# A first stage rearranged: one batch element's weight sum leaves TensorE for ScalarE and GpSimd, loads are reordered, buffers realigned

**Profile.** The page is one execution under the profiler, slowest core; times in us unless marked ns, Lnnn a source line. Parts: engine busy times, 40 slices in busy tenths (PEclk is TensorE's granted clock), DMA queues, the critical chain, the costliest instruction groups (busy, mean ns, idle before and its releaser), DMA issues.

```text
span 473.0 us, 6388 instructions
## 1 busy us (share of the span) xinstructions
PE 457.4 (97%) x2056; PEld 376.1 (80%) x2056; DVE 365.1 (77%) x465; ACT 326.3 (69%) x622; POOL 297.8 (63%) x294
## 2 busy tenths in 40 slices
PE   5899999999999999999999999999999999998995
PEld 4687888888888888888888888888888888785874
DVE  2797766888887776667868888877768787899876
ACT  5448467777787667766677777776667767887652
POOL 0068575776767766667766668676675676669710
PEclk9999999999999999999999999999999999999999
DMA  6950030075310654004022040120400000000043
GB/s 139 357 195 2 0 103 31 1 185 84 90 45 0 172 94 108 30 2 134 0 63 71 2 133 2 47 87 1 133 1 0 1 1 1 1 0 1 1 77 103
DMA packets 58641, 29.54 MB, mean 62 GB/s; under 512 B 40560, under 2 KB 52464, under 8 KB 58608
## 3 DMA queue, kind: packets, MB, share of 16 engines
q1 hardware_dynamic: 58064, 28.60, 22.5%
q10 hardware_dynamic: 544, 0.52, 0.3%
HBM read 27.02 MB, written 2.10 MB: 62 GB/s over the span
## 4 chain that ended last, share of the span: by engine, by line
PE 89%; DVE 5%; DMA 1%; ACT 1%; issue 1%; SPq 1%; DVEq 0%
PE bank L798 21%; PE bank L732 18%; PE bank L738 18%; PE bank L734 18%; PE bank L801 10%; PE bank L700 2%; DMA l_nat<-in_L_cond_weight_dram 1%; DVE g_f L1018 1%; PE bank L680 1%; DVE h_lo L1025 1%; DVE w_nat L888 1%; SPq L260 1%; DVE t_lo L976 1%; PE bank L811 0%; ACT t_hi L476 0%
## 5 line engine op out<-in xcount | busy, mean ns | idle before, releaser
L738 PE MATMUL bank<-t_lo,gu_hi 128*128 128x512 f32 x392 | 152.9, 390 | 0.6 <-DVE t_lo L976 0.4
L732 PE MATMUL bank<-t_hi,gu_hi 128*128 128x512 f32 x392 | 153.1, 391 | 0.3 <-ACT u_f L521 0.3
L734 PE MATMUL bank<-t_hi,gu_lo 128*128 128x512 f32 x392 | 152.6, 389 | 0.0
L1025 DVE TENSOR_TENSOR h_lo<-g_f,h_hi 128x512 fp32r<-128x512 f32 x112 | 114.4, 1021 | 36.0 <-ACT h_hi L547 35.9
L547 ACT ACTIVATE h_hi<-g_f 128x512 fp32r<-128x512 f32 x112 | 70.4, 630 | 45.6 <-DVE g_f L1013 34.7
L798 PE MATMUL bank<-h_hi,dn_lo 128*128 128x512 f32 x224 | 87.8, 392 | 2.4 <-DVE h_lo L1025 2.4
L402 POOL TENSOR_TENSOR gu_lo<-s_f,gu_hi 128x512 fp32r<-128x512 f32 x56 | 73.7, 1317 | 24.8 <-ACT gu_hi L502 24.8
L738 PEld LDWEIGHTS bank<-t_lo,gu_hi 128*128 128x128 f32 x392 | 73.6, 188 | 17.2 <-DVE t_lo L976 1.3
L798 PE MATMUL bank<-h_hi,dn_hi 128*128 128x512 f32 x224 | 87.2, 389 | 0.0
L732 PEld LDWEIGHTS bank<-t_hi,gu_hi 128*128 128x128 f32 x392 | 73.6, 188 | 16.4 <-ACT u_f L521 0.8
L734 PEld LDWEIGHTS bank<-t_hi,gu_lo 128*128 128x128 f32 x392 | 73.6, 188 | 15.1
(11 more groups left out here) (108 smaller groups left out, 591.4 us busy)
## 6 DMA issues: line engine op xcount, KB each, us to landing
raw_gu<-n_L_cond_skill_gate_dram SPq DMA_DIRECT2D x8, 512.0 KB, 4.1
raw_gu<-in_L_cond_skill_up_dram SPq DMA_DIRECT2D x8, 512.0 KB, 5.5
raw_dn<-n_L_cond_skill_down_dram SPq DMA_DIRECT2D x8, 512.0 KB, 6.4
l_nat<-in_L_cond_weight_dram SPq DMA_DIRECT2D x4, 512.0 KB, 6.2
x_nat<-in_x_dram SPq DMA_DIRECT2D x4, 512.0 KB, 9.8
raw_gu<-_L_cond_shared_gate_dram SPq DMA_DIRECT2D x4, 512.0 KB, 5.4
raw_gu<-in_L_cond_shared_up_dram SPq DMA_DIRECT2D x4, 512.0 KB, 6.2
raw_dn<-_L_cond_shared_down_dram SPq DMA_DIRECT2D x4, 512.0 KB, 7.1
```

The lines of the kernel that those rows point to most:

```text
L732: nc.tensor.matmul(bank[:, :], gu_hi[:, n % 2, a, w, :], t_hi[b][:, t, :], start=start, stop=False, skip_group_check=True)
L734: nc.tensor.matmul(bank[:, :], gu_lo[:, n % 2, a, w, :], t_hi[b][:, t, :], start=False, stop=False, skip_group_check=True)
L738: nc.tensor.matmul(bank[:, :], gu_hi[:, n % 2, a, w, :], t_lo[b][:, t, :], start=False, stop=True, skip_group_check=True).then_inc(made, 1)
L1025: nc.vector.tensor_tensor(h_lo[:, t, :], g_f[:, t, :], h_hi[:, t, :].bitcast(F32), ALU.subtract).then_inc(hlo_ok, 1)
```

**Old kernel.**

- time, median of 3 runs: 474.82 us (474.80 to 474.93)
- profiled execution, its time / its span: 474.92 / 473.0 us
- busy: TensorE / its weight loads / VectorE / ScalarE / GpSimd: 457.4 / 376.1 / 365.1 / 326.3 / 297.8 us
- TensorE busy in 0 to 60 us / 60 to 390 us / 390 to 473 us: 51.16 / 330.0 / 76.28 us
- granted TensorE clock: 1.00 in every slice
- first x transposes start: 18.15 us
- first mixed product starts: 20.85 us
- first gate product starts: 30.95 us
- first down product starts: 54.15 us

**Reference program.**

```python
# layer 0: base weight plus a mixture of 8 LoRA pairs of rank 16
out  = einsum('btc,oc->bto', x, W_base) + b_base
h    = einsum('btc,erc->bter', x, As)
x = x + out + einsum('bter,eor,be->bto', h, Bs, cond) * 2.0
# layer 1: masked mixture of 8 weights
w_bot = einsum('bg,got->bot', cond, weight * mask)
x = x + einsum('bnt,bot->bno', x, w_bot) + bias
# layer 2: shared gated MLP plus the top 2 of 8 experts, gelu, inner size 1024
# layer 3: the argmax expert's gated MLP, silu, inner size 512
```

**Change tried.**

- Element 1's weight sum: ScalarE scales each weight (`scale_l1`), GpSimd adds the eight up, and TensorE only transposes the sum (`w1t`). The scaled identities and the 32 products per element-1 sum are gone. Mask and identity are now put on after the transposes, by VectorE, for both elements (`w1_mask`).
- Element 0's sum stays on VectorE, but its running total lies in a PSUM bank.
- Eleven identity products stand at the very top of TensorE's work.
- The identity is added to W0 by products; for element 0 the base weight is too (`w0_base`), and ScalarE copies the result out.
- The per-row LoRA scale is made from the replicated condition and a mask that GpSimd makes, in place of the two element-wise loads. The two `lora_b` loads go to ScalarE's queue. The layer-1 weights come in eight loads in place of four; the first shared gate and up weights come in two halves, and element 1's x ahead of the second half.
- TensorE's order: x transposes of the second chunk come after the first half of the applying product of chunk 0; the opening products of two banks go.
- Two pads put the large buffers at multiples of 512 bytes.

```diff
+        head_pad = sb("head_pad", [P, 96])
-        pad = sb("pad", [P, 8])
+        pad = sb("pad", [P, 56])
...
-            load_l1(0)
-            for k in range(KD):
-                sp.dma_start(bs_nat[:, k, :, :], lora_b[:, k * P:(k + 1) * P, :].rearrange("e p r -> p e r")
-                             ).then_inc(s_bs, 16)
-            load_l1(1)
-            with nc.allow_non_contiguous_dma(reason="columns"):
-                for b in range(B):
-                    sp.dma_start(cond_er[:, b:b + 1], bass.AP(cond.tensor, b * G, [[1, G], [0, R], [1, 1]])
-                                 ).then_inc(s_er, 16)
-            sp.dma_start(as_nat[:, :], lora_a.rearrange("e r c -> (e r) c")).then_inc(s_as, 16)
-            load_l1(2)
-            load_l1(3)
+            for g in range(G):
+                if g == 2:
+                    sp.dma_start(as_nat[:, :], lora_a.rearrange("e r c -> (e r) c")).then_inc(s_as, 16)
+                load_l1(g)
             sp.dma_start(mask_nat[:, :, :], l1_mask.rearrange("(k p) d -> p k d", p=P)).then_inc(s_mask, 16)
             sp.dma_start(wb[:, :, :], w_base.rearrange("(k p) d -> p k d", p=P)).then_inc(s_wb, 16)
             load_x(0, 0)
-            load_x(0, 1)
...
+            load_x(0, 1)
+            load_shared_gu(0, slice(0, QW // 2), s_rgu[0])
+            load_x(1, 0)
+            load_x(1, 1)
+            load_shared_gu(0, slice(QW // 2, QW), s_rgu0b)
+            load_shared_dn(0)
+            load_shared(1)
...
+            for g in range(1, G):
+                pool.wait_ge(w1_part, g + 1)
+                if g == 1:
+                    first = w1_part_f(0)
+                else:
+                    pool.wait_ge(w1_sum[1], g - 1)
+                    first = w1_nat1
+                nc.gpsimd.tensor_tensor(w1_nat1, first, w1_part_f(g), ALU.add).then_inc(w1_sum[1], 1)
...
-            for g in range(G):
-                nc.scalar.activation(diag[:, g, :], ident[:, :], ACT.Copy, scale=cond_r[:, 1, g:g + 1]
-                                     ).then_inc(diag_ok, 1)
+            for k in range(KD):
+                act.dma_start(bs_nat[:, k, :, :], lora_b[:, k * P:(k + 1) * P, :].rearrange("e p r -> p e r")
+                              ).then_inc(s_bs, 16)
+            def scale_l1(g):
+                act.wait_ge(s_l1[g], 16)
+                if g >= 4:
+                    act.wait_ge(w1_sum[1], max(1, g - 4))
+                nc.scalar.activation(w1_part_f(g), l1_nat[:, g, :, :].rearrange("p k d -> p (k d)"), ACT.Copy,
+                                     scale=cond_r[:, 1, g:g + 1]).then_inc(w1_part, 1)
...
             act.wait_ge(maskt_tp, 1)
-            nc.scalar.activation(mask_t[:, :, :].rearrange("p k d -> p (k d)"), banks[4][:, :], ACT.Copy
+            nc.scalar.activation(mask_t[:, :, :].rearrange("p k d -> p (k d)"), banks[6][:, :], ACT.Copy
                                  ).then_inc(maskt_ok, 1)
+            act.wait_ge(w0_mm, 1)
+            nc.scalar.activation(w0i[:, :, 0, :], w0_bank(0)[:, :].rearrange("p (k d) -> p k d", k=KD), ACT.Copy
+                                 ).then_inc(w0_ok, 1)
+            scale_l1(7)
...
+            for i in range(11):
+                nc.tensor.matmul(banks[0][:, 0:P], ident[:, :], ident[:, :], start=True, stop=True,
+                                 skip_group_check=True)
...
-            for g in range(4):
-                w1_sum(g)
...
-            xt(0, 0)
-            pe.wait_ge(w1n_ok, KD)
-            pe.wait_ge(maskt_ok, 1)
-            for k in range(KD):
-                for o in range(KD):
-                    mm = nc.tensor.transpose(banks[4][:, k * D + o * P:k * D + (o + 1) * P],
-                                             w1_nat[:, o, k * P:(k + 1) * P], ident[:, :])
-            mm.then_inc(w1t_tp, 1)
-            pe.wait_ge(w0_ok, KD * B)
-            xt(0, 1)
-            pe.wait_ge(s_b0, 16)
-            pe.wait_ge(w1_ok, 1)
-            m_product(0)
-            for g in range(6, G):
-                w1_sum(g)
-            for c in range(CH):
-                x2(0, c)
+            pe.wait_ge(s_mask, 16)
+            for k in range(KD):
+                for o in range(KD):
+                    mm = nc.tensor.transpose(banks[6][:, k * D + o * P:k * D + (o + 1) * P],
+                                             mask_nat[:, o, k * P:(k + 1) * P], ident[:, :])
+            mm.then_inc(maskt_tp, 1)
+            w1t(0)
+            w0_base()
+            xt(0, 0)
+            pe.wait_ge(w0_ok, 1)
+            m_product(0)
+            pe.wait_ge(s_b0, 16)
+            be(0)
+            x2(0, 0, 0)
+            w1t(1)
+            pe.wait_ge(w0_ok1, KD)
+            xt(0, 1)
+            x2(0, 0, 1)
+            x2(0, 1, 0)
+            x2(0, 1, 1)
...
             pe.wait_ge(mlo_ok, 1)
-            pe.wait_ge(w1_masked, KD)
-            open_bank(b_ps[0])
             m1(0)
-            pe.wait_ge(w1b_ok, KD)
             pe.wait_ge(be_ok, 1)
             m_product(1)
+            be(1)
             pe.wait_ge(m1_cp, 1)
             m2(0)
-            m6(0)
             pe.wait_ge(x2_f, 2)
             xt(1, 0)
+            m6(0)
+            pe.wait_ge(x2_f, 4)
+            xt(1, 1)
             m7(0)
```

More of the change, by code:

```diff
@@ L146, in cond_residual_stack @@
         tp_ps = banks[6:8]
-        s_cond, s_er, s_bs, s_as, s_wb, s_mask, s_b0, s_b1 = (
-            sem(n) for n in ("cond_in", "er_in", "bs_in", "as_in", "wb_in", "mask_in", "b0_in", "b1_in"))
+        s_cond, s_bs, s_as, s_wb, s_mask, s_b0, s_b1 = (
+            sem(n) for n in ("cond_in", "bs_in", "as_in", "wb_in", "mask_in", "b0_in", "b1_in"))
         s_x = [[sem(f"x_in{b}{c}") for c in range(CH)] for b in range(B)]
-        s_l1 = [sem(f"l1_in{n}") for n in range(G // 2)]
+        s_l1 = [sem(f"l1_in{g}") for g in range(G)]
         s_rgu = [sem(f"raw_gu_in{n}") for n in range(QPP)]
+        s_rgu0b = sem("raw_gu_in0b")
         s_rdn = [sem(f"raw_dn_in{n}") for n in range(QPP)]
@@ L198, in m_bank, with w1_part_f, w1t_bank, w0_bank @@
             return banks[5] if b == 0 else banks[4]
+        w1_nat1 = u_f[:, 0, 0, :]
+        def w1_part_f(g):
+            return g_f[:, g % 4, :]
+        def w1t_bank(b):
+            return banks[4] if b == 0 else banks[7]
+        def w0_bank(b):
+            return banks[1 + 2 * b]
         def be_bank(b):
@@ L266, in load_x, with load_shared_gu, load_shared_dn, load_shared @@
                              ).then_inc(s_x[b][c], 16)
[L268 to L279 removed]
+            def load_shared_gu(slot, part, loaded):
+                lo = slot * QW + part.start
+                cols = slice(lo, lo + part.stop - part.start)
+                for a, w in ((0, sh_gate), (1, sh_up)):
+                    sp.dma_start(raw_gu[:, slot, a, :, part],
+                                 w[:, cols].rearrange("(k p) c -> p k c", p=P)).then_inc(loaded, 16)
+            def load_shared_dn(slot):
+                cols = slice(slot * QW, (slot + 1) * QW)
+                sp.dma_start(raw_dn[:, slot, :, :],
+                             sh_down[cols, :].rearrange("(j p) d -> p j d", p=P)).then_inc(s_rdn[slot], 16)
+            def load_shared(slot):
+                load_shared_gu(slot, slice(0, QW), s_rgu[slot])
+                load_shared_dn(slot)
+            for g in range(G):
+                if g == 2:
+                    sp.dma_start(as_nat[:, :], lora_a.rearrange("e r c -> (e r) c")).then_inc(s_as, 16)
+                load_l1(g)
             sp.dma_start(mask_nat[:, :, :], l1_mask.rearrange("(k p) d -> p k d", p=P)).then_inc(s_mask, 16)
@@ L422, in weights @@
                 low_s(n, 0)
-                low_s(n, 1)
+                if n:
+                    low_s(n, 1)
             weights(0)
-            for i in (T1, T4, B22):
+            low_t(0, B21)
+            low_s(0, 1)
+            for i in (B22, T1, T4):
                 low_t(0, i)
@@ L447, in _ @@
             act.wait_ge(ident_ok, 1)
-            act.wait_ge(s_cond, 16)
-            for g in range(G):
-                nc.scalar.activation(diag[:, g, :], ident[:, :], ACT.Copy, scale=cond_r[:, 1, g:g + 1]
-                                     ).then_inc(diag_ok, 1)
[L453 to L461, removed]
+            nc.scalar.activation(pad[:, 0:4], ident[:, 0:4], ACT.Copy).then_inc(warm, 1)
+            for k in range(KD):
[7 more added lines that the diff above has]
+                                     scale=cond_r[:, 1, g:g + 1]).then_inc(w1_part, 1)
+            for g in range(2):
+                scale_l1(g)
             act.wait_ge(loras_ok, 1)
@@ L468, in _ @@
             nc.scalar.activation(bs_t[:, :], banks[5][:, 0:D], ACT.Copy).then_inc(bst_ok, 1)
+            for g in range(2, 4):
+                scale_l1(g)
+            for b in range(B):
+                act.wait_ge(r_neg, b + 1)
+                nc.scalar.activation(top_e[:, b, :], top_v[:, b, :], ACT.Exp, bias=neg_m[:, b:b + 1],
```

(162 more changed lines are left out.)

120 lines of the change are left out of this document (49 added, 71 removed).

**Effect.** Change in run time: -0.69%.

The kernel after the change takes 471.37 us (median of four runs, 471.27 to 472.14) against 474.82 us: 3.45 us less, a ratio of 0.9931 with a 95% interval of 0.9915 to 0.9947. The profiled execution took 471.27 us with a span of 469.3 us.

What follows compares the result with a forecast made beforehand. TensorE, never idle from 53 to 390 us, was the bound, so only an earlier first gate product counts. Terms 1.9 + 0.5 + 1.3 + 1.1 + 1.7 - 2.1 give 4.4 us less; with 0.4 allowed for pace, 470.8 us, range 468.3 to 473.4.

Steps and rivals of the forecast that it cites:

- an earlier start of the first gate product: End of the first stage, at 30.9 us before: the change is worth what it moves this start; sum 4.4 us less.
- The two condition loads: Load queue at the start: dropping the element-wise condition loads shortens the loads by 1.5 to 2 us.
- The start of the mixed product: First stage: earlier through fewer VectorE additions (1.3 us), one set of transposes less (1.1) and shorter loads (1.7).
- VectorE's additions: Ahead of the second x transposes: four VectorE additions of 1.34 us go, entered in the sum as 1.3.
- one set of transposes: Ahead of the mixed product: it waits for one set of transposes, not two, saving 1.1 us.
- The way from there to the first gate product: Mixed product to first gate product: sum products (1.9 us) and opening products (0.5) go; 2.1 us comes back.
- two opening products: TensorE ahead of the first gate product: two opening products of 0.23 us each go.
- the transposes: Between the applying products: four transposes (0.5 us) and the second x transposes (1.1 us) come back.
- waiting for the low half of the mixed matrix: TensorE ahead of the first gate product: about 0.5 us of this waiting comes back.
- GpSimd's sum is off the path: First stage: seven additions, 9.1 us from about 6 us on, done by 16 us, ahead of the first gate weights.
- the one that the prediction named: Up to the first gate product: slow TensorE pace and late gate weights cost 6 us, giving 476.5 us; slower 0.05.
- TensorE's pace: First-stage preparation: if the slow pace returns for part of it, 1 to 2 us go; 0.4 allowed.

**Why the prediction was right, and where its steps missed.**

The forecast was 470.8 us, 4.0 us less than before; measured were 471.37 us, 3.45 us less. The direction and the place were right: all but 0.3 us of the gain lies ahead of the first down product. Not every step held, and the nearness of the two numbers is in part luck. The forecast put the whole gain into an earlier start of the first gate product; that start moved by 2.81 us, not by 4.0. Another 0.62 us was won from there to the first down product, where element 1's part of the first stage is done (0.36 us less work on TensorE, 0.26 us less waiting), and 0.27 us of waiting behind that; the forecast had neither.

**The main cause.** The first stage ends earlier. Two parts of it are measured. Taking the two element-wise condition loads out of the kernel before, with all buffers left at places of equal alignment, gave 1.45 us (474.71 to 473.26 us); putting them back into the kernel after the change cost 1.5 us. The rest, about 2.0 us, is the other order of loads and work, with the sixteen sum products (1.89 us) off TensorE; no run splits it further. In the traces the largest piece is that VectorE ended element 0's weight sum at 12.32 us in place of 16.93. The gain shows in the profile as an earlier first gate product (30.95 to 28.14 us) and first down product (54.15 to 50.72 us), with the same 487 products in each 110 us behind them.

**The two condition loads, right in size.** Forecast 1.5 to 2 us, measured 1.45 and 1.5. From 8.5 to 9.5 us the engines moved 22 GB/s before, 266 in the kernel before without the two loads, and 386 after the change. The `lora_b` packets of 64 bytes stayed, on another queue. While they were in the same queue the rate fell to 84 GB/s from 5 to 6 us, and to 108 with the condition loads out; after the change it was 276. Whether that comes from their move or from the new order, no run separates. In the Trainium skill, DMA: Bandwidth & Descriptors, Rules for kernel authors, a strided or non-contiguous last dimension lowers to one descriptor per element, with the advice to rearrange it. The two loads bring one float to each of 128 partitions, and the trace agrees: putting them back added 272 packets (59,248 against 58,976) for their 256 floats.

**The start of the mixed product, right in size by luck.** Forecast 4.1 us earlier (1.3 for VectorE's additions, 1.1 for one set of transposes, 1.7 for the loads), measured 4.51 (20.85 to 16.34). The parts came out otherwise. Element 0's weight sum ended 4.6 us earlier, where only 1.7 had been put down to the loads. With the condition loads taken out of the kernel before, it ended at 15.14 us in place of 16.93, so they explain 1.8 of the 4.6; the other 2.8 go with the new order, sizes and queues of the loads, which no run splits. From the sum's end to the mixed product, where the additions and transposes were to save 2.4 us, it took 4.0 us in place of 3.9. They are gone from there, but VectorE now has the router's operations ahead of the mask and the identity (12.24 to 14.58 us), and GpSimd's additions slow several of these, as told below.

**The way from there to the first gate product, wrong.** It took 10.10 us before; the forecast took off 2.4 for removed products and added 2.1, which makes 9.8 us. It took 11.80. The mixed product itself spread from 1.7 to 2.3 us, because its second half waited for VectorE's mask and identity, and there is a wait of 1.24 us ahead of the second chunk's products. The profile names no releaser for it; by the kernel's waits it is the low half of x, which VectorE reads out of the bank that these products write, and which it makes only behind element 1's mask, from 24.56 us on. Those two make 1.8 of the 2.0 us. The smaller terms nearly cancel: two opening products of 0.23 us were taken off, but only one lay on this way (the other stood at 39.5 us); the transposes took 1.2 us, not 1.6; and the applying products, now broken into groups, took 0.6 us more, where 0.5 us of waiting for the low half of the mixed matrix had been put in. The step missed because it moved work to VectorE and added up only TensorE's durations.

**"GpSimd's sum is off the path", wrong.** The additions end at 17.45 us, not by 16, and what they cost is not their own end. They slow VectorE's operations with both inputs in SBUF, two of which stand ahead of the mixed product: the router's two-column sum took 1.24 us and one identity addition 1.17. With six of the seven additions cut to 16 columns, which leaves out most of element 1's sum, these took 0.16 and 0.29 us and the kernel 468.94 us, 2.4 us less. So the additions gave back 2.4 of the 5.9 us that the change won without them. The profiled pair shows 0.8 of it (first gate product at 27.36 us against 28.14), in an execution in which TensorE ran at half clock for 3 us; that slowed VectorE operations are behind the whole 2.4 us is the likely reading, not shown in a trace. The Trainium skill, SBUF — State Buffer, Who interferes with whom, says that a VectorE instruction with two SBUF inputs contends with a GpSimd instruction that reads SBUF, and one with at most one SBUF input (outside the 2-port modes) does not. The trace agrees: 1103 against 292 ns for the first kind, 411 against 422 for the second, and five additions of element 0's running sum, whose total lies in PSUM, took 4.19 us beside GpSimd's full additions and 4.19 beside the cut ones. That suggests what the total in PSUM is good for; no run put it back into SBUF.

**The pads, left out of the forecast.** They were taken as neutral, since they add no work. In one sense they are: 487 products in 110 us before and after. But the change also adds and drops small tiles ahead of the moving operands, and without the pads these would have started 64 bytes past a multiple of 128. The kernel after the change without its pads took 478.31 us: slower than before by 3.6 us. That is the strongest way in which this change could have ended on the other side, and not the one that the prediction named: TensorE at its slow pace up to the first gate product and GpSimd late with the gate weights, at a cost of 6 us (6 us on top of its sum of 470.4 us are 476.4, not the 476.5 that it gives). In the kernel after the change the granted clock stayed at 1.00 in that stretch and TensorE waited for no gate weights.

**TensorE's pace, allowed for at 0.4 us, not settled.** Without the eleven identity products the kernel took 470.79 us, not distinguishable from 471.37, so they bought nothing that can be measured. But the pace can cost. With the additions cut, the one execution with a mean granted clock of 0.994 took 470.47 us and the three at 0.998 to 1.000 took 468.53 to 469.20. After the change, the one at 0.996 took 472.14 us and the three at 0.998 or 0.999 took 471.27 to 471.38. In the slow one with the additions cut, TensorE's products for W0, held up by the half clock, ended at 15.04 us, and ScalarE's copy of them ended at 15.66, right ahead of the mixed product at 15.73. No run changes the pace alone.

**What to carry to other kernels.**

When small tiles are added or removed, work out where the large matmul operands start afterwards; here 32 or 64 bytes cost 7 to 10 us of 471, two to three times what the change won, and an experiment that adds a tile must keep them in place too. When a sum is moved to GpSimd, list what VectorE runs at the same time with both inputs in SBUF; a two-column operation on the path can cost as much as GpSimd's 512 columns, while one with an input in PSUM costs what it did. And where work moves from TensorE to VectorE at the same time, redo the sum with VectorE's queue, in its order.

**What the runs showed of the hardware.**

**Where the moving operands start.** The start is worked out, not read from a trace: the sum of the tiles ahead, each taken as a multiple of 32 bytes, with the program's four constant tiles in front. "In place" means that a pad was resized to keep the start where it had been, "shifted" that it moved.

| kernel | start of `t_hi`, bytes past a multiple of 512 | products in 110 us | time, us |
|---|---|---|---|
| before | 384 | 487 | 474.82 |
| before, element loads out, in place | 384 | 487 | 473.26 |
| before, element loads out, shifted | 448 | 479 | 480.13 |
| after | 0 | 487 | 471.37 |
| after, no pads | 448 | 479 | 478.31 |
| after, element loads back, in place | 0 | 487 | 472.88 |
| after, element loads back, shifted | 32 | 474 | 482.48 |

Of the four places tried, the multiples of 128 (384 and 0) ran at full pace, 64 and 32 past one did not, 32 being worse. Multiples of 512 bought nothing over 384 past one. The Trainium skill, SBUF — State Buffer, Operand start alignment, asks for a multiple of the element size, as a rule of what is legal; the runs here put a price on finer places. What happens inside is open: in the kernel before with `t_hi` and `t_lo` shifted by 64 bytes, the down products, whose own operands did not move, slowed as well (397 against 389 ns), so it is not only a slower read of the shifted operand.

**TensorE's clock in the first stage.** In the profiled execution after the change the granted clock stayed at 1.00. In the one with the additions cut it fell to 0.50 (1.2 GHz) from 9 to 12 us, after TensorE had finished the identity products near 6 us and done 0.20 and 0.18 us of work in the two microseconds from 6 to 8:

```profile
6.00:7.00 1.00, 0.20 (x2) 1.00 1.11 364
7.00:8.00 1.00, 0.18 (x2) 1.00 1.09 378
8.00:9.00 1.00, 0.53 (x3) 1.00 1.08 380
9.00:10.00 1.00, 1.00 (x5) 0.50 1.09 383
10.00:11.00 1.00, 1.00 (x4) 0.50 1.08 381
```

After the change the two microseconds from 6 to 8 held 0.65 and 0.44 us of work: the identity products ended at 6.65 us in place of 6.20, and the `lora_b` load landed 0.7 us earlier. The record is not the whole of TensorE's pace: without the identity products it showed 1.00 throughout, with 3 and 5 products per us at 9 and 10 us.
